# First edge pass of a graph network: sums of weights and of maxima by two wide products of ones instead of eight narrow ones

**Profiler page.** How to read it: one execution, slowest core, us unless ns; L and a number is a source line. 1 busy time by engine, 2 the same in 40 slices (tenths; PEclk the granted TensorE clock), 3 DMA queues, 4 the chain that set the end, 5 groups by cost and what they waited for, 6 DMA issues and landing times. The chain is left out here.

```text
span 4263.1 us, 76891 instructions
## 1 busy us (share of the span) xinstructions
PE 3642.8 (85%) x20694; PEld 3005.7 (71%) x20695; DVE 2123.1 (50%) x6556; ACT 1407.9 (33%) x1961; POOL 2813.3 (66%) x2929
## 2 busy tenths in 40 slices
PE   3849999998589999999998868888888875999997
PEld 1639999997458888888888845555565643877775
DVE  4864444443555555555556744444444446444442
ACT  2310000000231111111115756666666655444441
POOL 4667777777257777777741067777777755777772
PEclk8655555555675555555558987777777776999998
DMA  4731211111463222222223233333333323111112
GB/s 145 240 121 53 54 54 54 54 54 53 131 220 80 76 80 77 79 80 76 79 51 101 58 115 105 101 101 105 101 106 100 106 74 90 52 51 51 51 51 52
DMA packets 259298, 371.09 MB, mean 87 GB/s; under 512 B 53950, under 2 KB 180469, under 8 KB 258933
## 3 DMA queue, kind: packets, MB, share of 16 engines
q0 software_dynamic: 90624, 185.78, 15.9%
q1 hardware_dynamic: 167865, 179.51, 13.8%
q10 hardware_dynamic: 576, 3.15, 0.2%
HBM read 322.48 MB, written 45.75 MB: 86 GB/s over the span
## 5 line engine op out<-in xcount | busy, mean ns | idle before, releaser
L881 POOL DMA_INDIRECT m_rows<-table,e_idx x1048 | 1006.8, 961 | 329.1 <-issue 291.6
L881 POOL DMA_INDIRECT m_hT<-table,e_idx x560 | 535.0, 955 | 169.6 <-issue 143.2
L881 POOL DMA_INDIRECT e_rows<-table,e_idx x480 | 462.1, 963 | 144.7 <-issue 142.0
L1264 PE MATMUL e_agg<-e_weights,m_ones 128*128 128x32 f32 x1568 | 481.7, 401 | 0.0
L1264 PEld LDWEIGHTS e_agg<-e_weights,m_ones 128*128 128x128 f32 x1568 | 428.4, 333 | 0.0
L1701 PE MATMUL e_z<-e_edge,e_w 128*128 128x512 f32 x392 | 262.0, 804 | 171.7 <-DVEq L1782 158.1
L881 POOL DMA_INDIRECT m_more<-table,e_idx x336 | 320.7, 955 | 102.0 <-issue 82.6
L1590 PE MATMUL e_out<-e_counts,e_nodes 128*128 128x256 bf16 x2964 | 380.3, 278 | 0.0
L1930 PE MATMUL e_x<-e_key,e_rows_T 128*128 x1568 | 373.3, 420 | 2.5 <-DMA e_key<-key_dram 2.5
L1432 ACT ACTIVATE e_counts<-e_count 128x832 bf16<-128x832 f32 x304 | 262.4, 864 | 314.7 <-PE e_count L1583 314.7
L1930 PEld LDWEIGHTS e_x<-e_key,e_rows_T 128*128 128x128 f32 x1568 | 352.4, 330 | 8.9 <-issue 5.6
(11 more groups left out here) (326 smaller groups left out, 6934.9 us busy)
## 6 DMA issues: line engine op xcount, KB each, us to landing
e_edge<-edge_T SPq DMA_DIRECT2D x98, 512.0 KB
lu_place<-lo_dram SPq DMA_DIRECT2D x49, 512.0 KB
e_key<-key_dram SPq DMA_DIRECT2D x98, 256.0 KB
m_rows<-table,e_idx POOLq DMA_INDIRECT x1088, 2.5
key_dram<-key_out SPq DMA_DIRECT2D x13, 1024.0 KB, 4.8
table<-m_rows SPq DMA_DIRECT2D x39, 256.0 KB, 2.3
m_hT<-table,e_idx POOLq DMA_INDIRECT x608, 2.5
e_rows<-table,e_idx POOLq DMA_INDIRECT x528, 2.5
```

The source lines that it names most:

```text
L881: pool.indirect_dma_start(rows[:, t, :], None, table, bass.IndirectOffsetOnAxis(ap=idx[:, t:t + 1], axis=0)).then_inc(landed[t * len(lande ...
L1264: ins = pe.matmul(to[:, 1:3, cols], m.ones[:], both[:, t, :, :], start=False, stop=(t == C - 1))
```

**Old kernel.**

| what | value |
|---|---|
| median of three runs | 4267.64 us (4254.4 to 4267.8) |
| profiled execution, its span | 4263.1 us |
| the stretch 700 to 750 us, in the middle of this edge pass: TensorE busy | 48.84 of 50 us |
| the same stretch: VectorE busy | 22.05 us |
| the same stretch: GpSimd busy | 37.81 us |
| the same stretch: granted TensorE clock | 0.50 |
| the stretch 1000 to 1050 us, near the end of the pass: TensorE busy | 37.04 of 50 us |
| the same stretch: GpSimd busy | 38.14 us |

**Task.**

```python
h = x @ W
a_s, a_d = h @ att_src, h @ att_dst
e = leaky_relu(a_s[src] + a_d[dst], 0.2)
m = segment_max(e, dst)
p = exp(e - m[dst])
denom = segment_sum(p, dst)
alpha = p / denom[dst]
out = segment_sum(h[src] * alpha[:, None], dst)
```

**Patch.** On the narrow path the eight products of ones (32 columns each) become two products of ones per chunk, one for the weights of all 8 tiles and one for the maxima, each of 128 columns and each into its own half of the partitions. They no longer go to the tile's place in the window: the 8 tiles lie side by side in PSUM, 16 columns each. VectorE therefore adds the window of rows once, as before, and then each of the 8 tiles at its own node offset. Neighbouring tiles can overlap by a node, so each of these adds waits for the one before it. VectorE loads 8 offsets for each chunk, where it loaded one. The bank's clearing covers 256 columns in place of 384. Gathers, ring and waits between the engines stay.

```diff
+                    def add_narrow(at):
+                        bases = bases_of(v, nc, k, m.base_i, at.chunk, None)
+                        window = acc[:, 0, ds(bases[0], CW)]
+                        v.wait_ge(s.agg_ready, at.n + 1)
+                        v.tensor_tensor(window, window, agg[at.b][:, 0:CW], ALU.add).then_inc(s.added, 1)
+                        for t, base in enumerate(bases):
+                            window = acc[:, 1, ds(base, W_NARROW)]
+                            v.wait_ge(places_added, at.n * C + (t + 1))
+                            v.tensor_tensor(window, window, agg[at.b][:, CW + t * W_NARROW:CW + (t + 1) * W_NARROW], ALU.add).then_inc(places_added, 1)
+                        v.wait_ge(s.added, at.n + 1)
+                        v.wait_ge(places_added, at.n * C + (C + 1))
+                        v.sem_inc(s.agg_free, 1)
+                        v.sem_inc(s.rows_free[at.r], 1)
...
-                        clear_bank(pe, m, agg[at.b], 3 * CW)
+                        clear_bank(pe, m, agg[at.b], (3 if wide else 2) * CW)
...
+                            for kind in range(2):
+                                pe.matmul(agg[at.b][kind * HALF:(kind + 1) * HALF, CW:2 * CW], m.ones[:, 0:HALF], both[:, :, kind, :],
+                                          start=False, stop=False)
+                            for t in range(C):
+                                ins = pe.matmul(to[:, 0, ds(rel[t], W)], s.rows[at.r][:, t, :], both[:, t, 0, :], start=False, stop=(t == C - 1))
```

More of the change, by code:

```diff
@@ L1171, in attention_edges @@
         diff_ready, p_ready, weights_ready = sem("diff_ready"), sem("p_ready"), sem("weights_ready")
-        windows, cleared = sem("windows"), sem("cleared")
+        windows, cleared, places_added = sem("windows"), sem("cleared"), sem("places_added")
         s.idx = [sb(f"idx{b}", [P, len(s.rows) * C], I32) for b in range(2)]
@@ L1242, in add @@
                         v.sem_inc(s.rows_free[at.r], 1)
-                    over_chunks_lagged(v, k, wide, weigh, add, lambda w: next_window(v, m, windows, w), SHARED)
+                    if not wide:
+                        v.sem_inc(places_added, 1)
+                    over_chunks_lagged(v, k, wide, weigh, add if wide else add_narrow, lambda w: next_window(v, m, windows, w), SHARED)
                 both_paths(v, m, path)
@@ L1260, in sums @@
                         both = weights[at.b].rearrange("p (t a w) -> p t a w", a=2, w=W)
[L1261 to L1264, removed]
+                        if wide:
+                            for t in range(C):
+                                cols = ds(rel[t], W)
+                                pe.matmul(to[:, 0, cols], s.rows[at.r][:, t, :], both[:, t, 0, :], start=False, stop=False)
+                                ins = pe.matmul(to[:, 1:3, cols], m.ones[:], both[:, t, :, :], start=False, stop=(t == C - 1))
+                        else:
+                            for kind in range(2):
+                                pe.matmul(agg[at.b][kind * HALF:(kind + 1) * HALF, CW:2 * CW], m.ones[:, 0:HALF], both[:, :, kind, :],
+                                          start=False, stop=False)
+                            for t in range(C):
+                                ins = pe.matmul(to[:, 0, ds(rel[t], W)], s.rows[at.r][:, t, :], both[:, t, 0, :], start=False, stop=(t == C - 1))
                         ins.then_inc(s.agg_ready, 1)
```

**Outcome.** Change in run time: +1.2%.

The changed kernel takes 4314.81 us (median of 4 runs, 4310.6 to 4316.28) against 4264.83 us of the kernel before beside it: a ratio of 1.0118, 95% interval 1.0103 to 1.0132. It is slower by 50 us, and the profiled spans say the same: 4313.0 against 4263.1 us.

A forecast was written before the change was run, and what follows sets the result against it. The prediction took the last gather, plus one chunk's products and adds, to end the edge pass. Products about 2.2 us shorter and adds 1.2 to 2.3 us longer gave about 0.5 us less: 4267 us, range 4255 to 4275.

The forecast's parts named there:

- the gathers and not the busy TensorE end the pass: Edge pass: it ends with GpSimd's last gather plus one chunk's products and adds; gathers cost about 10.05 us a chunk.
- TensorE's products: Edge pass, TensorE: a chunk's products would take 4.5 to 5.4 us, about 2.2 us less than before.
- the two products of ones: TensorE, each chunk: two products of 128 columns, estimated at one to two 0.45 us slots each, 0.9 to 1.8 us.
- VectorE's chunk: Edge pass, VectorE: its chunk, 4.35 us without adds, would become some 7.5 to 8.5 us with adds and loads.
- The adds: VectorE, behind each chunk's products: adds grow from 0.80 us to 2.0 to 3.1 us, 1.2 to 2.3 us more.
- 0.35 us for a step with a register wait: VectorE's eight dependent adds: steps start 0.21 us apart, which a register wait may make 0.35 us.
- still under 10.05 us: Edge pass before the last chunk: VectorE's 7.5 to 8.5 us stays below a chunk's gathers, so nothing changes there.
- the lead of the 24-chunk ring: Edge pass: TensorE, needing some 7.4 us a chunk, works off chunks gathered ahead and stands idle near the end.
- The tail: Last chunk of the edge pass: only its balance of products and adds counts, about 0.5 us less, -1 to +0.1.
- The way to the slower side: Edge pass: adds with register loads over 5.7 us put VectorE behind the gathers; at 11 us a chunk, about 4360 us.

**Why the prediction was wrong.**

The prediction was 4267 us, with a range of 4255 to 4275 us and 0.86 for no change; the kernel takes 4314.81 us. The main cause of the loss: VectorE became the limit of the edge pass. Its adds behind each chunk's products grew from 0.80 to 2.60 us, its mean chunk became 8.45 us, and it has 98 chunks (of 8 tiles of 128 edges) to do in a time in which the gathers leave 7.87 us for each. 98 x (8.45 - 7.87) are 57 us; the pass grew by 49.5 us, since the tail behind the last gathered rows, some 8 us before, is contained in VectorE's own time. With VectorE's adds put back and the new products kept the kernel took 4260.85 us against 4264.13 us of the kernel before beside it, and the kernel before with 1.8 us of dependent steps added to VectorE's chunk took 4318.45 us.

Point by point:

- That the gathers and not the busy TensorE end the pass of the kernel before was right. TensorE's products fell by some 2.8 us a chunk, and where VectorE's adds were put back that brought no gain clear of the noise.
- TensorE's products were put at 4.5 to 5.4 us a chunk, about 2.2 us less. They measured 4.2 us: the two products of ones take 0.63 us together, less than the 0.9 to 1.8 us estimated. The 7.16 us read for the sixteen products before also held the 0.14 us from their end to the add. This miss did not decide the outcome.
- VectorE's chunk was put at 7.5 to 8.5 us. It measured 7.86 us where it runs evenly, and 8.45 us on average with the gaps between its instructions. The adds were put at 2.0 to 3.1 us and measured 2.60 us. Its 0.35 us for a step with a register wait, behind the upper bound, stood in no row; the adds start 0.32 us apart. So none of VectorE's terms was mis-sized.
- VectorE's chunk was held to be "still under 10.05 us", the time of a chunk's eight gathers, so that nothing would change before the last chunk. This is the step that failed. It compared VectorE's chunk with a chunk of gathers, as if both engines had the same number of chunks to do. They have not: GpSimd fetches the rows of 21 chunks ahead, so when the pass begins it has 616 gathers left, 77 chunks, while VectorE has all 98. 77 x 10.05 us are 774 us, and divided by 98 that is 7.9 us. The prediction had what it needed for this: it named the lead of the 24-chunk ring, which TensorE works off at some 7.4 us a chunk, but did not hold VectorE's chunk against it. With 104 of the early gathers left to the pass in both kernels, so that it begins with 8 chunks fetched, the comparison held: 720 gathers leave 9.2 us for each chunk, and the changed kernel's pass took 916.2 us against 917.1 us.
- The tail was forecast as about 0.5 us shorter. With the early gathers cut, where the gathers again end the pass, the time from the last chunk's first product to the end of its last add fell from 7.97 us (1197.35 to 1205.32) to 6.92 us (1196.22 to 1203.14), 1.05 us less, and the pass by 0.8 us. The direction was right, and the term was not the one that counted.
- The way to the slower side that was named, VectorE passing the gathers, was the right mechanism with the wrong threshold. It needed adds of over 5.7 us by the prediction, and the adds of 2.60 us were enough.

**What to carry to other kernels.**

A producer that has a lead when a stage begins must be compared by the work that is left, not by the rate: its remaining time, divided by all the items that the consumer still has, is what the consumer may spend on one (here 7.87 us, not 10.05 us). And the slack of an engine is read against that number before work is moved to it. VectorE's wait of 2.25 us for TensorE in a chunk was slack only as long as TensorE was the slower of the two. With the new products and the old adds VectorE needed 6.03 us for a chunk; with some 0.6 us of gaps (8.45 less 7.86 us in the changed kernel), an estimate of what was free is little over 1 us. Many small steps that must wait for one another can cost far more than their work: with the eight adds at disjoint places, where none waits (and the sums land at wrong nodes), they took 1.38 us less in a chunk, and the loss was gone at 4259.71 us. No run here shows a correct kernel that keeps the new products without the loss.

**What the runs showed of the hardware.**

Eight VectorE adds of 16 columns took 2.38 us when each waited on a semaphore of the one before, 0.32 us from start to start, and 1.00 us when none did, 0.12 us from start to start, though one add alone is shown with 0.17 us in both. In the section "The DRAIN you can't avoid" of VectorE: DVE Perf Modes, the Trainium skill states that eight copies take the same 13.88 us with a semaphore after each as with one only behind the last. The runs here show otherwise for adds this small: removing the waits saved more than the 1.00 us that the adds took without them. How much of this is the wait as such stays open: the adds without waits also shared one offset, each add has a register instruction of 57 ns of its own with the waits and without, and two dependent steps without one, in the kernel before, start 0.21 us apart (708.10 and 708.31 us).

A 32-bit product of 128 columns with 64 columns of weights cost about 0.31 us (two in 0.63 us), less than the 0.43 us of a product of 16 or 32 columns with 128 columns of weights, at the same granted clock of 0.50, the lower of its two levels (1.2 GHz). TensorE's granted clock was 0.50 in the windows of the pass whether it was busy for 48.84 or for 25.15 of 50 us.
